# An audio tower with eight experts: first loads on two queues, a new layout of orders, and evacuations split

**Trace summary.** How to read it: one execution, slowest core, us unless ns; L and a number is a source line. 1 busy time by engine, 2 the same in 40 slices (tenths; PEclk the granted TensorE clock), 3 DMA queues, 4 the chain that set the end, 5 groups by cost and what they waited for, 6 DMA issues and landing times.

```text
span 469.5 us, 8116 instructions
## 1 busy us (share of the span) xinstructions
PE 435.5 (93%) x3284; PEld 372.6 (79%) x3284; DVE 256.7 (55%) x558; ACT 218.4 (47%) x367; POOL 95.0 (20%) x91
## 2 busy tenths in 40 slices
PE   1779997999999999999999979999999999999991
PEld 1257785887788877899979869899898998988981
DVE  3357984446764396984373552734637236355370
ACT  4358651653335333254473633735447146354460
POOL 1037951213200200014300154030120300301001
PEclk9869998999999999999999999999999999999997
DMA  8945244000000003997899999999799497740000
GB/s 257 256 139 161 57 136 118 1 0 1 1 1 1 0 2 135 404 381 286 216 407 406 391 408 360 391 400 391 278 340 373 144 364 291 258 157 19 1 1 26
DMA packets 46303, 93.41 MB, mean 199 GB/s; under 512 B 3442, under 2 KB 3588, under 8 KB 46261
## 3 DMA queue, kind: packets, MB, share of 16 engines
q1 hardware_dynamic: 42679, 84.49, 50.8%
q0 software_dynamic: 2592, 6.47, 4.0%
q10 hardware_dynamic: 990, 1.84, 1.3%
HBM read 82.57 MB, written 10.99 MB: 199 GB/s over the span
## 4 chain that ended last, share of the span: by engine, by line
PE 83%; DMA 6%; DVE 5%; SPq 2%; issue 1%; ACT 1%; POOL 0%; DVEq 0%; POOLq 0%; ACTq 0%
PE ps_s L986 33%; PE ps_p L986 25%; PE ps_t L986 22%; DMA xt<-in_x 3%; SPq L445 2%; DVE stats L723 2%; PE ps_t L1041 1%; DMA raw<-in_w_tok 1%; DMA xs_rows<-h 1%; PE ps_t L1140 1%; DVE nbias L732 1%; PE ps_p L1195 1%; DVE xT_lo L737 1%; DVE wout_lo L737 1%; DVE h L767 1%
## 5 line engine op out<-in xcount | busy, mean ns | idle before, releaser
L986 PE MATMUL ps_s<-xTe,ring 128*128 128x150 f32 x1024 | 136.2, 293 | 3.3 <-issue 2.4
L986 PEld LDWEIGHTS ps_s<-xTe,ring 128*128 128x128 f32 x1024 | 133.2, 191 | 5.8 <-issue 5.8
L737 DVE TENSOR_TENSOR wout_lo<-ring,wout_hi 128x512 fp32r<-128x512 f32 x128 | 84.2, 689 | 23.8 <-ACT wout_hi L688 23.3
L688 ACT ACTIVATE wout_hi<-ring 128x512 fp32r<-128x512 f32 x128 | 78.6, 626 | 7.9 <-PE ps_t L986 3.4
L698 ACT ACTIVATE hmT<-ps_s 128x600 f32<-128x600 f32 x32 | 21.5, 671 | 109.9 <-PE ps_s L986 109.9
L737 DVE TENSOR_TENSOR hm_lo<-hmT,hm_hi 128x512 fp32r<-128x512 f32 x32 | 22.1, 691 | 75.9 <-ACT hm_hi L692 75.9
L986 PE MATMUL ps_t<-wout_hi,hm_hi 128*128 128x512 f32 x128 | 51.7, 404 | 0.5 <-DVE wout_lo L737 0.5
L986 PE MATMUL ps_t<-wout_lo,hm_hi 128*128 128x512 f32 x128 | 50.0, 391 | 0.0
L986 PE MATMUL ps_t<-wout_hi,hm_lo 128*128 128x512 f32 x128 | 49.9, 390 | 0.0
L556 POOL DMA_INDIRECT out<-eorow,to_idx x8 | 8.1, 1015 | 155.3 <-DVE eorow L965 155.0
L986 PEld LDWEIGHTS ps_t<-wout_hi,hm_hi 128*128 128x128 f32 x128 | 24.0, 188 | 8.6 <-DVE wout_lo L737 3.4
(11 more groups left out here) (168 smaller groups left out, 721.1 us busy)
## 6 DMA issues: line engine op xcount, KB each, us to landing
ring<-in_wi SPq DMA_DIRECT2D x32, 1024.0 KB, 14.1
ring<-in_wout SPq DMA_DIRECT2D x32, 1024.0 KB, 14.4
xt<-in_x SPq DMA_DIRECT2D x8, 480.0 KB, 4.3
xs_rows<-h SPq DMA_DIRECT2D x8, 301.2 KB, 5.0
raw<-in_w_tok SPq DMA_DIRECT2D x4, 512.0 KB, 7.0
out<-h SPq DMA_DIRECT2D x8, 240.0 KB
h_rows<-h SPq DMA_DIRECT2D x8, 240.0 KB
xrow<-xs_rows ACTq DMA_DIRECT2D x6, 300.0 KB, 7.6
```

Of the source, the lines that this page charges most:

```text
L688: nc.scalar.activation(wouts[0][:, n % WB], ring[s][:, n % 4], ACT.Copy).then_inc(wo_hi, 1)
L737: return nc.vector.tensor_tensor(lo, src, hi.bitcast(F32), ALU.subtract)
L986: return nc.tensor.matmul(o, a, b, start=first, stop=last, **kw)
```

**Starting point.**

| what | value |
|---|---|
| median of 3 runs | 470.19 us (469.18 to 472.82) |
| the profiled execution | 471.25 us, span 469.5 us |
| busy over the span | TensorE 93%, VectorE 55%, ScalarE 47%, GpSimd 20% |
| TensorE busy, granted clock, 20 to 30 us | 3.37 us, 0.54 |
| TensorE busy, granted clock, 70 to 78 us | 4.48 us, 1.00 |
| TensorE busy, granted clock, 78 to 82 us | 4.00 us, 0.61 |
| VectorE and GpSimd busy, 40 to 60 us | 18.57 and 19.76 us |
| mean busy share of the DMA engines, 0 to 10 and 10 to 20 us | 0.77 and 1.05 |

**Computes.**

```python
x = x[:, :240].reshape(64, 15, 1024)               # 960 tokens
h = layer_norm(layer_norm(x, g1, b1) @ W + b, g2, b2)       # 1024 -> 512
a = layernorm(h); q, k, v = elu(a@Wq.T)+1, elu(a@Wk.T)+1, a@Wv.T   # 16 heads of 32
h = h + (q @ (k.T @ v) / (q . k.sum + 1e-6)) @ Wo.T          # per batch and head
t = layernorm(h); probs = softmax(t @ gate.T); top1 = argmax(...)
# each expert takes its first 150 tokens, in order of the tokens
dispatch = einsum("tec,th->ech", sec_mask, t)
eout = gelu(dispatch @ wi) @ wo                    # 512 -> 2048 -> 512, eight experts
out = h + einsum("tec,ech->th", combine_weights, eout)
```

**Change tried.**

- The loads of the first two input tiles, the column vectors, the identity and the three bias rows are issued by ScalarE; the sync engine issues the four embedding weights at once.
- The first square weight (`load_w(2)`) is issued behind the third input tile, the constants and the gate behind the fifth.
- The zeros come from the last three tiles of `vsb`, not of `h2`; the wait for their writes moves from `h_stats` to `v_copy`.
- The evacuation of an expert's main rows waits for the last matmul of the down blocks only; the rest block has an evacuation and a semaphore (`o_sb`) of its own.
- The table `PLAN` has new numbers. Most steps keep their neighbours; these rows show the front of it.

```diff
-    "h_stats": (25.74, 36.26, 40.52, 46.91, 52.85, 63.35, 96.81, 110.11,),
+    "h_stats": (25.74, 33.13, 40.55, 49.32, 52.84, 63.70, 96.81, 110.11,),
-    "embed": (17.14, 25.48, 33.96, 40.26, 46.56, 57.07, 90.95, 101.70,),
-    "embed_b": (22.69, 31.17, 37.47, 43.77, 49.79, 60.30, 93.76, 106.27,),
+    "embed": (17.14, 26.93, 33.96, 40.26, 46.56, 57.07, 90.95, 101.70,),
+    "embed_b": (22.69, 30.08, 37.47, 43.77, 49.79, 60.30, 93.76, 106.27,),
-    "wt_lo": (9.47, 10.26, 12.00, 12.79, 13.58, 14.37, 20.92, 22.13,),
+    "wt_lo": (9.57, 10.36, 12.10, 12.89, 14.40, 15.91, 18.49, 21.79,),
-        14.57, 15.88, 22.59, 25.91, 30.12, 34.41, 37.37, 40.93, 44.45, 47.44, 53.20, 56.66, 75.89, 83.08, 97.17,
+        12.51, 13.82, 23.03, 26.85, 31.28, 33.80, 37.37, 40.53, 43.67, 47.28, 53.34, 57.09, 74.55, 75.19, 97.17,
...
-        15.47, 20.20, 23.49, 27.58, 31.83, 35.54, 38.52, 42.36, 45.35, 48.75, 54.69, 58.69, 78.87, 83.98, 98.65,
+        13.68, 15.19, 23.93, 27.75, 32.18, 34.97, 38.27, 42.39, 44.90, 48.18, 54.68, 58.82, 76.19, 76.91, 98.65,
...
-    "x_rec": (8.80, 19.78, 21.71, 31.41, 38.10, 49.47, 66.42, 75.95,),
-    "x_stats": (4.90, 16.20, 17.99, 28.81, 33.75, 43.50, 60.84, 66.84,),
+    "x_rec": (8.90, 19.30, 22.60, 31.54, 40.13, 47.60, 63.28, 70.84,),
+    "x_stats": (5.00, 16.70, 20.00, 28.89, 36.20, 43.11, 60.68, 68.24,),
...
-            sp.dma_start(xt[:, 0], x_t[0]).then_inc(x_in[0], 16)
-            sp.dma_start(vec[:], cols).then_inc(vec_in, 16)
-            load_wt(0)
-            load_wt(1)
-            sp.dma_start(fst[:], first).then_inc(fst_in, 16)
-            load_wt(2)
-            load_wt(3)
-            sp.dma_start(xt[:, 1], x_t[1]).then_inc(x_in[1], 16)
-            sp.dma_start(gb[:], g2b2b).then_inc(gb_in, 16)
-            load_w(2)
-            sp.dma_start(cst[:], consts).then_inc(c_in, 16)
-            sp.dma_start(gsb[:], gate.rearrange("(k p) e -> p k e", p=P)).then_inc(gate_in, 16)
+            for n in range(4):
+                load_wt(n)
             for t in range(2, NT):
                 sp.wait_ge(xT_ps, 2 * (t - 1))
                 sp.dma_start(xt[:, t % 2], x_t[t]).then_inc(x_in[t % 2], 16)
+                if t == 2:
+                    load_w(2)
+                elif t == 4:
+                    sp.dma_start(cst[:], consts).then_inc(c_in, 16)
+                    sp.dma_start(gsb[:], gate.rearrange("(k p) e -> p k e", p=P)).then_inc(gate_in, 16)
                 if t < 5:
                     n = t + 1
...
-            z = h2[0:CH, NT - 3:NT].rearrange("p c d -> p (c d)")[:, 0:2 * C2]
+            z = vsb[0:CH, NT - 3:NT].rearrange("p c d -> p (c d)")[:, 0:2 * C2]
...
-            nc.gpsimd.memset(h2[:, NT - 3:NT], 0.0).then_inc(z_set, 1)
+            nc.gpsimd.memset(vsb[:, NT - 3:NT], 0.0).then_inc(z_set, 1)
...
+                if e >= 1:
+                    pool.wait_ge(o_sb, e + 1)
                 pool.indirect_dma_start(
                     out=quarters(out), out_offset=bass.IndirectOffsetOnAxis(ap=to_idx4[:, e:e + 1], axis=0),
...
+            act.dma_start(xt[:, 0], x_t[0]).then_inc(x_in[0], 16)
+            act.dma_start(vec[:], cols).then_inc(vec_in, 16)
+            act.dma_start(fst[:], identity).then_inc(fst_in, 16)
+            act.dma_start(xt[:, 1], x_t[1]).then_inc(x_in[1], 16)
+            act.dma_start(gb[:], g2b2b).then_inc(gb_in, 16)
...
                 elif step == "v_copy":
                     act.wait_ge(v_ps, i + 1)
+                    if i == NT - 3:
+                        act.wait_ge(z_out, Z_COUNT)
...
                     dve.wait_ge(h_ps, i + 1)
-                    if i == NT - 3:
-                        dve.wait_ge(z_out, Z_COUNT)
...
-                        dve.wait_ge(rest_done, e + 1)
+                            combined(0, eorow[:, 0])
+                            dve.wait_ge(o_sb, 1)
+                            combined_rest(0, eorest[:, 0]).then_inc(eo0_rdy, 1)
+                        dve.wait_ge(wo_used, BLOCKS * (e + 1))
                         if i >= 1:
                             dve.wait_ge(eo_out[q], 2 * 16 * i)
-                        combined(e, ps_y, ps_o[:, 0:P]).then_inc(y_sb, 1)
+                        combined(e, ps_y).then_inc(y_sb, 1)
+                        dve.wait_ge(rest_done, e + 1)
+                        combined_rest(e, ps_o[:, 0:P]).then_inc(o_sb, 1)
...
                 tokens = pe.value_load(counts[0:1, e:e + 1], min_val=0, max_val=TOKENS)
+                if e >= 1:
+                    pe.wait_ge(o_sb, e)
                 with pe.If(tokens > P):
```

More of the change, by code:

```diff
@@ L57 @@
 PLAN = {
[L58 to L64, removed]
@@ L65 @@
-    "att_hi": (119.83, 128.77, 156.04, 163.94, 177.60, 185.15, 192.70, 199.80,),
-    "att_lo": (122.20, 140.73, 156.94, 166.32, 178.50, 186.07, 193.60, 200.89,),
-    "attend": (117.26, 126.56, 154.24, 162.14, 175.80, 183.35, 190.90, 198.00,),
+    "aT_hi": (50.09, 57.73, 60.56, 65.15, 107.22, 109.76, 114.96, 124.26,),
+    "aT_lo": (51.16, 59.96, 62.47, 67.10, 109.39, 111.95, 115.98, 125.16,),
+    "a_norm": (46.30, 51.71, 58.66, 61.89, 68.50, 106.53, 110.40, 119.97,),
+    "a_rec": (45.62, 48.90, 57.98, 59.54, 67.82, 94.30, 108.97, 119.29,),
@@ L68 @@
+    "a_root": (42.36, 47.92, 56.80, 58.37, 67.25, 92.45, 105.44, 118.74,),
+    "a_stats": (38.99, 46.04, 55.40, 56.55, 65.54, 71.44, 104.04, 117.34,),
+    "a_turn": (49.35, 56.63, 59.86, 63.09, 105.83, 109.06, 114.03, 123.33,),
+    "att_hi": (119.06, 128.36, 156.04, 163.94, 177.60, 184.20, 191.75, 199.84,),
+    "att_lo": (119.96, 129.26, 156.94, 166.37, 178.50, 185.10, 192.90, 200.74,),
+    "attend": (117.26, 126.56, 154.24, 162.14, 175.80, 182.40, 189.95, 198.04,),
     "bc": (104.49, 164.67,),
@@ L69 @@
     "bias": (13.10,),
-    "bias_add": (23.23,),
+    "bias_add": (22.34,),
     "bias_mid": (17.40,),
     "bias_sum": (19.93,),
[L73 to L76, removed]
-    "embed": (17.14, 25.48, 33.96, 40.26, 46.56, 57.07, 90.95, 101.70,),
-    "embed_b": (22.69, 31.17, 37.47, 43.77, 49.79, 60.30, 93.76, 106.27,),
-    "gate": (163.68, 166.50, 172.02, 182.36, 187.12, 200.03, 202.18, 209.76,),
@@ L80 @@
-    "gate_copy": (166.08, 170.34, 175.22, 184.47, 193.00, 201.61, 203.71, 212.68,),
-    "gate_mean": (56.09,),
[L82 to L88, removed]
@@ L89 @@
-    "h_stats": (25.74, 36.26, 40.52, 46.91, 52.85, 63.35, 96.81, 110.11,),
-    "index": (201.85, 209.22, 214.10,),
-    "kq": (79.13, 83.13, 91.69, 93.69, 139.09, 143.63, 152.19, 154.19,),
-    "ksum": (77.51, 80.33, 90.79, 91.43, 138.19, 141.45, 151.29, 151.93,),
+    "den": (97.27, 158.01,),
+    "den_copy": (99.20, 159.61,),
+    "den_inv": (100.60, 161.05,),
+    "dispatch": (201.06, 207.82, 208.81, 210.79, 211.78, 213.06, 214.05, 215.04,),
+    "embed": (17.14, 26.93, 33.96, 40.26, 46.56, 57.07, 90.95, 101.70,),
@@ new lines @@
+    "embed_b": (22.69, 30.08, 37.47, 43.77, 49.79, 60.30, 93.76, 106.27,),
+    "gate": (163.68, 166.50, 172.02, 185.68, 193.23, 200.07, 202.22, 209.80,),
+    "gate_copy": (166.13, 169.97, 175.27, 188.34, 196.14, 201.46, 203.56, 212.63,),
+    "gate_mean": (56.09,),
+    "gate_mid": (57.69,),
+    "gb": (25.84, 32.87,),
+    "gb_copy": (28.13, 34.44,),
+    "h_affine": (35.65, 38.34, 50.79, 53.60, 62.15, 68.49, 101.09, 114.39,),
+    "h_norm": (31.92, 36.46, 48.21, 52.65, 61.20, 67.54, 100.14, 113.44,),
@@ L93 @@
+    "h_rec": (28.47, 35.78, 47.18, 51.97, 58.40, 66.68, 99.46, 112.76,),
+    "h_root": (27.84, 35.23, 42.65, 51.42, 54.94, 65.80, 98.91, 112.21,),
+    "h_stats": (25.74, 33.13, 40.55, 49.32, 52.84, 63.70, 96.81, 110.11,),
+    "index": (201.70, 209.19, 214.05,),
+    "kq": (78.61, 83.77, 88.41, 94.33, 138.40, 143.63, 148.91, 154.19,),
+    "ksum": (75.55, 82.87, 85.53, 93.43, 136.28, 140.75, 146.03, 151.31,),
     "mask": (
-        113.98, 114.68, 115.38, 116.08, 120.80, 121.50, 123.34, 124.04, 130.10, 130.80, 131.50, 132.20, 157.78,
@@ L95 @@
-        158.48, 159.18, 159.88, 172.42, 173.12, 173.82, 174.52, 179.83, 180.53, 181.23, 181.93, 187.38, 188.08,
-        189.22, 189.92, 194.44, 195.14, 195.84, 196.96,
-    ),
[L98 to L102, removed]
+        113.18, 113.88, 114.58, 115.28, 120.80, 121.50, 122.20, 122.90, 130.40, 131.10, 131.80, 132.50, 157.78,
@@ L103 @@
+        158.95, 159.65, 160.35, 172.47, 173.17, 173.87, 174.57, 179.34, 180.04, 180.74, 181.44, 186.24, 186.94,
+        187.64, 188.58, 194.04, 194.74, 195.44, 196.38,
+    ),
+    "near": (192.46, 205.76, 212.89,),
+    "pick": (189.28, 204.40, 211.59,),
+    "place": (199.11, 208.10, 213.33,),
+    "project": (123.77, 151.45, 159.35, 167.49, 179.57, 187.16, 194.22, 203.21,),
+    "q_div": (106.09, 106.81, 107.53, 108.25, 167.09, 167.81, 168.53, 169.25,),
     "qk": (
-        69.11, 71.75, 75.11, 77.75, 80.39, 83.03, 85.67, 88.31, 129.84, 132.48, 135.61, 138.25, 140.89, 143.53,
+        69.11, 72.47, 75.11, 77.75, 80.39, 83.03, 85.67, 88.31, 129.84, 132.97, 135.61, 138.25, 140.89, 143.53,
@@ L107 @@
     "qk_elu": (
```

(78 more changed lines are left out.)

**Predicted.** TensorE was taken as the limit from about 28 us to the end. Terms 4.5 + 1 + 3.5 + 1.5 + 2 = 12.5 us took 470.2 to 457.7 us, range 453 to 464.

**Outcome.** Run time went down by 2.7%.

The kernel after the change takes 456.79 us (median of 4 runs, 456.69 to 458.80), the kernel before 469.69 us (median of 4 runs, 467.66 to 472.82, three of them already in the table of before). The ratio is 0.973, with a 95% interval of 0.967 to 0.979: 12.9 us less, and by the interval 10 to 15. The profiled execution took 456.69 us, with a span of 454.9 us against 469.5.

A forecast was written before the change was run, and what follows sets the result against it.

The forecast's parts named there:

- the end: End of kernel: main rows' evacuation no longer waits for the rest block; last scatter about 2 us earlier.
- the first gap: Front, TensorE stands 6.6 us around the late third tile: 4.5 us back plus about 1 us of clock; some 2 stay.
- a slower kernel: Front: weights on the other queue delay first tile 3 us, VectorE and GpSimd swallow both gaps; about 472 us, chance 0.03.
- The order: Front, VectorE's order: second tile's work ahead of third tile's statistics, with earlier loads, returns 4.5 us plus about 1 clock.
- The second gap: Front, VectorE waits 7.4 us for zero writes: all 3.5 us of TensorE's stand go, plus about 1.5 us of clock.

**Why the prediction was right, and where a step of it was not.**

The main cause of the gain is that TensorE, the limit of this kernel, is rid of two idle stretches in the front, and with each of the products at the lower clock behind it. The larger was the wait for the third input tile, queued behind 1 MB of square weights: in two kernels that differ only in that place of the loads, the median time was 454.92 us with the tile ahead and 460.55 us with the weights ahead (one of four runs of the latter took 456.68). The other was the wait for the zero writes: with the zeros taken from h again, all else changed, the kernel took 461.32 us against 456.79. The prediction named both, and the end. That its 12.5 us lie so near the measured 12.9 is in part luck, as two misses cancelled: the first gap gave 3.4 us more than forecast, and the second queue cost 1.9 us that no term of the sum held.

- **The first gap was mis-sized.** It was to give 5.5 us: 4.5 of idle time and 1 of clock, with some 2 us of the wait staying behind the second tile's normalisation. In the traces it gave 8.9 us, measured from the embedding's first product to the first tile's evacuation (14.87 to 32.56 us before, 16.64 to 25.41 after). Of these, 6.8 us lie ahead of the second tile's transposes: no wait of TensorE stayed, as the normalisation was done at 19.7 us and TensorE had products for the bias until 21.6. The other 2.1 us lie behind them and are clock: before, embedding products started 0.43 us apart at a granted clock of 0.50, after a stand of 6.6 us; in the kernel after the change they start 0.23 us apart at 1.00. These are the two levels, 1.2 and 2.4 GHz. Shorter stands cost as much: with the old loads and the new order, twelve products started 0.43 us apart, which cost 2.4 us, shortly after TensorE had stood 2.0 and 0.7 us. The Trainium skill, in "TensorE: Matmul & The Clock Gate" (Part 1: The HAM clock gate), says that the throttled state is the default and that activity lifts it; the rows agree, with 0.43 us behind the wait and 0.23 us later on.
- **The cost of the second queue was left out of the sum.** A later first tile stood in the prediction only as the way to a slower kernel. It came, smaller than the 3 us feared there: the first tile was in use 2.1 us later (7.05 against 4.96 us) though issued at the same 0.75 us, and the embedding began 1.8 us later. In all eight traces the first tile is in use at 6.30 to 7.05 us with two queues and at 4.74 to 5.09 with one. With the first loads put back on one queue, and the third tile still ahead of the square weights, the kernel took 454.92 us, 1.9 us less than the whole change. On one queue the first tile's bytes go ahead of the weights': 0.46 MB had moved by 3.5 us. On two, ScalarE's queue had by then moved 0.04 MB, and from 3.5 to 5.5 us it moved 0.39 MB while the weights' queue moved 0.23. So the tile starts later, for a reason that no run shows, and then shares the DMA engines. The Trainium skill, in "DMA: Bandwidth & Descriptors" (Issuing engines are not separate DMA queues), says that transfers started by different engines run on the same 16 DMA engines and interleave; the 0.39 beside 0.23 MB agree with that.
- **The order got credit that belongs to the loads.** The prediction put the second tile's work ahead of the third's statistics as half of the mechanism. With the old order and all else changed the kernel took 457.28 us, 0.5 us more, which is less than the runs spread (456.70 to 458.53 there, 456.69 to 458.80 with the new order). The order matters only while the tile is late: with the old loads and the new order TensorE stood 2.7 us there, against 6.6 us before. The order and the loads mend the same gap, so the prices of the parts undone singly (4.5 for the zeros, 1.7 for the split evacuation, 0.5 for the order, and 5.6 - 1.9 for the loads: 10.4 us) do not add up to 12.9.
- **The second gap was right.** 5 us were forecast, 3.5 of idle time and 1.5 of clock; undoing that part alone cost 4.5 us by the medians and 5.1 us in the trace, 3.3 of it idle time. What comes late in the new buffer is its next write, and not a reader as the prediction has it; nothing waited for it.
- **The end was right.** 2 us were forecast; the last scatter left 5.1 us after the rest block's start instead of 7.1, and with one evacuation again the kernel took 458.53 us, 1.7 us more.
- **Nothing was given back later.** From the end of the front to the last expert's rest block the traces have 238.5 us before and 238.8 after, so a front that ends 12.8 us sooner is kept.

What stays open: the third tile put ahead alone, in the kernel before, gained 4.5 us by the median of ten runs, less than the 8.9 us of the first gap in the full change. Its trace, of its fastest run, has the first gap closed, the second unchanged and the front ending 8.5 us sooner; what its other runs lose is not known. The prices also compare kernels that were not timed beside the whole change; the 454.92 and 460.55 us were timed beside each other.

**What to carry to other kernels.**

Where one engine is the limit, look for the transfers that it waits for at the start and put their bytes ahead of bulk that is needed later; here that place in a queue was worth 5.6 us, and a second queue for the same loads cost 1.9 us. Price an idle gap of TensorE with the products behind it that run at half the clock: in one case here these cost 2.4 us, and the waits 2.7. A scratch buffer for clearing memory belongs where its next writer comes late.

**What was not expected of the hardware.**

The kernels in which TensorE stood at the zero writes also spread most from run to run: 466.67 to 472.75 us before, 459.50 to 464.18 with the zeros from h, 460.81 to 467.20 with the third tile ahead alone; with the loads of before, where the first gap was open in part, it was 456.68 to 461.07. The kernel after the change spread from 456.69 to 458.80, with one queue from 454.73 to 455.81; with one evacuation, and no gap in the front, it was 458.07 to 461.19, so the gaps are not all of it. The mean granted clock of the executions goes along in part: 0.977 to 0.984 in the kernel before and 0.990 to 0.993 with one queue, but 0.990 in the longest run with one evacuation. The traces show one place where executions part. TensorE stands 2.3 to 3.0 us in every trace at one place of the experts' phase. Behind stands of 2.35, 2.43, 2.59, 2.63 and 2.70 us the next 43 matmuls took 7.4 us; behind one of 2.35 us, in the kernel with the third tile ahead alone, and one of 2.98 us, with the zeros from h, they took 5.77 us at a granted clock of 1.00. So the same stand costs 1.7 us of clock in one execution and none in another. What decides that was not tried.
